# Spreading the expert shares with a DMA broadcast instead of TensorE, and placing the next group's gate ahead of the last expert chunk

### What is the reference?

```python
gate_logits = y @ Wg + bg                          # y = layernorm(x)
weights, selected = top_k(gate_logits, 2)
weights = softmax(weights)
comb = einsum('sbk,sbke->sbe', weights, one_hot(selected, 8))
h = relu(einsum('sbd,edf->sbef', y, W1) + b1)
out = einsum('sbe,sbed->sbd', comb, einsum('sbef,efd->sbed', h, W2) + b2)
out = out + 0.5 * (relu(y @ Ws1 + bs1) @ Ws2 + bs2)
x = x + out
```

### What was edited?

- `spread` and its selection matrix are gone. ScalarE copies the eight unrounded share rows to SBUF, a DMA writes them to DRAM (`shares`), and two DMAs read them back, broadcast to 64 partitions each, for all four chunks at once. `weigh` multiplies by that tile.
- The gate and shared chunk of group i+1 moves from the head of step i+1 to a place ahead of expert chunk 3 of step i, on all engines.
- The transposes of the shares move from behind two output tiles to behind one; expert chunk 0 now comes behind the logits' transposes, not ahead of them.
- `weigh(0)` moves behind the third output eviction of VectorE.

```diff
-        self.pick_expert = sb("pick_expert", [P, z.HC, P], F32R)
...
-        nc.gpsimd.memset(pick[0][:], 1.0)
-        po.then(nc.gpsimd.memset(pick[1][:], 1.0))
-        for k in range(2):
-            po.then(nc.gpsimd.affine_select(out=pick[k][:], ...
-            last = nc.gpsimd.affine_select(out=pick[k][:], ...
...
+        def spread_shares(i, s):
+            width = sum(group_tiles(z, i))
+            sp.wait_ge(comb_ready, i + 1)
+            sp.dma_start(shares[s, :, 0:width], comb_T[:, 0:width]).then_inc(share_saved, 16)
+            wait_unless_first(sp, product_ready, HC * i)
+            sp.wait_ge(share_saved, 16 * i + 16)
+            for e in range(2):
+                sp.dma_start(share[e * HALF:(e + 1) * HALF, :, 0:width],
+                             shares[s].rearrange("(c e) n -> e c n", e=2)[e, :, 0:width].partition_broadcast(HALF)
+                             ).then_inc(share_loaded, 16)
...
                 load_z(i + 3, (r + 1) % 2)
+            spread_shares(i, r % 2)
             if not isinstance(i, int) or i > 0:
                 store(i - 1, (r - 1) % 4)
...  ScalarE
             act.wait_ge(comb_transposed, i + 1)
-            nc.scalar.activation(hid_low[0:COMB, s, SH, 0:width], gate_bank[0:COMB, 0:width], ACT.Copy
+            wait_unless_first(act, share_saved, 16 * i)
+            nc.scalar.activation(comb_T[:, 0:width], gate_bank[EXACT:EXACT + NE, 0:width], ACT.Copy
                                  ).then_inc(comb_ready, 1)
+            nc.scalar.activation(hid_low[0:COMB, s, SH, 0:width], gate_bank[0:COMB, 0:width], ACT.Copy)
...
                 layernorm(i + 2, (r + 2) % 4, (0, 1))
+            if more:
+                gate_and_shared(i + 1, 1 - s)
             relu(3)
...  VectorE
-                dve.wait_ge(weights_spread, HC * i + c + 1)
+                dve.wait_ge(share_loaded, 32 * i + 32)
...
-                                        spread_bank[:, 0:width], ALU.mult).then_inc(product_ready, 1)
+                                        share[:, c, 0:width], ALU.mult).then_inc(product_ready, 1)
...
-            weigh(0)
             lows(2)
...
             output(i - 1, (r - 1) % 4, 2)
+            weigh(0)
             lows(3)
...
+            if more:
+                shared_rest(i + 1, 1 - s)
             weigh(3)
...  TensorE
-            pe.wait_ge(y_low_ready, count_of(i, len(tiles)))
-            hidden(i, s, SH, gate_bank, gate_done)
-            expert_chunk(i, s, 0)
...
             last.then_inc(logits_back, 1)
+            expert_chunk(i, s, 0)
             transposes(0, 1)
             output(i - 1, 1 - s, 0)
-            output(i - 1, 1 - s, 1)
             pe.wait_ge(comb_in_ready, i + 1)
...
             last.then_inc(comb_transposed, 1)
+            output(i - 1, 1 - s, 1)
             transposes(2)
             expert_chunk(i, s, 1)
-            spread(i, s, 0)
             output(i - 1, 1 - s, 2)
             transposes(3)
             expert_chunk(i, s, 2)
-            spread(i, s, 1)
             output(i - 1, 1 - s, 3)
-            spread(i, s, 2)
+            if more:
+                gate_and_shared(i + 1, 1 - s)
             expert_chunk(i, s, 3)
-            spread(i, s, 3)
```

More of the change, by code:

```diff
@@ L115, in gnn_moe_kernel @@
     zbuf = nc.dram_tensor("zbuf", [z.NG * z.GN, z.D], F32, kind="Internal").ap()
+    shares = nc.dram_tensor("shares", [2, z.NE, z.GN], F32, kind="Internal").ap()
     with ExitStack() as ctx:
@@ L134, in gnn_moe_kernel @@
         with ExitStack() as scope:
-            experts(nc, scope, z, t, bank, ident, bn2_rows, ring, ew, zbuf, out)
+            experts(nc, scope, z, t, bank, ident, bn2_rows, ring, ew, zbuf, shares, out)
 def scan_and_edges(nc, scope, z, t, bank, ident, node_affine, attn_rows, bn1, bias_rows, ring, gsum):
@@ L1107, in combine_nodes @@
     iota_i = sb("iota_i", [P, GT, NE], I32)
-    pick = [sb(f"pick{k}", [COMB, HC, P]) for k in range(2)]
-    no_weight = sb("no_weight", [P, HC * P])
     g2, b2 = sb("g2", [P, DC]), sb("b2", [P, DC])
@@ L1400, in split_low @@
                 dve.wait_ge(e_loaded, 16 * LOADS)
-                dve.wait_ge(tables, 4)
+                dve.wait_ge(tables, 3)
                 nc.vector.tensor_scalar(w_out[:, SH, :], w_out[:, SH, :], w_out_scale[:, 0:1], None, ALU.mult
@@ L1417, in split_low @@
             if i == W_OUT + CH + 1:
-                nc.vector.tensor_scalar(ew.pick_expert[:].rearrange("p c m -> p (c m)"), no_weight[:], 0.0, None,
-                                        ALU.mult)
                 o.then(nc.vector.tensor_copy(ew.expert_no[:], iota_i[:]))
-                o.then(nc.vector.tensor_tensor(ew.pick_expert[0:COMB], pick[0][:], pick[1][:], ALU.add))
         nc.vector.memset(flags[:, :, :, 4:], 0.0)
@@ L1425, in _ @@
         nc.vector.memset(ones2[:], 1.0)
-        nc.vector.memset(no_weight[:], 0.0)
         nc.vector.memset(w_out[:, SH, :], 0.0).then_inc(e_set, 1)
@@ L1537, in in_fours, with experts @@
         step(i, i % 4)
-def experts(nc, scope, z, t, bank, ident, bn2_rows, ring, ew, zbuf, out):
+def experts(nc, scope, z, t, bank, ident, bn2_rows, ring, ew, zbuf, shares, out):
     def sb(name, shape, dt=F32):
@@ L1550, in experts @@
     w_in_high, w_in_low, w_out_high, w_out_low = ew.w_in_high, ew.w_in_low, ew.w_out_high, ew.w_out_low
-    b_hidden, expert_no, pick_expert = ew.b_hidden, ew.expert_no, ew.pick_expert
+    b_hidden, expert_no = ew.b_hidden, ew.expert_no
+    EXACT = COMB
     assert NG % 4 == 0
@@ L1568, in experts @@
     y_high, y_low = sb("y_high", [P, 2, DC, GN], F32R), sb("y_low", [P, 2, DC, GN], F32R)
-    logits_T = sb("logits_T", [NE, GN])
+    of_expert = sb("of_expert", [EXACT + NE, GN])
+    logits_T, comb_T = of_expert[0:NE], of_expert[EXACT:EXACT + NE]
+    share = sb("share", [P, HC, GN])
     top, top_at = sb("top", [P, GT, 8]), sb("top_at", [P, GT, 8], U32)
@@ L1574, in experts @@
     chosen = [sb(f"chosen{k}", [P, GT, NE]) for k in range(2)]
-    comb = sb("comb", [P, GT, NE])
     comb_high = sb("comb_high", [P, GT, NE], F32R)
     comb_in = sb("comb_in", [P, GT, P])
+    comb = comb_in[:, :, EXACT:EXACT + NE]
     shared_relu = sb("shared_relu", [P, GN])
@@ L1594, in experts @@
               "comb_ready"))
-    hidden_done, relu_ready, weights_spread, product_ready, hid_high_ready, hid_low_ready = map(
-        sem, ("hidden_done", "hidden_relu_ready", "weights_spread", "product_ready",
-              "hid_high_ready", "hid_low_ready"))
+    share_saved, share_loaded = sem("share_saved"), sem("share_loaded")
+    hidden_done, relu_ready, product_ready, hid_high_ready, hid_low_ready = map(
+        sem, ("hidden_done", "hidden_relu_ready", "product_ready", "hid_high_ready", "hid_low_ready"))
     out_done, out_ready = sem("out_done"), sem("out_ready")
     t_bank, hid_bank, out_bank = bank[0:2], bank[2:4], bank[4:6]
-    gate_bank, spread_bank = bank[6], bank[7]
+    gate_bank = bank[6]
     logits_rows = gate_bank[:, 0:GT * NE].rearrange("p (t e) -> p t e", t=GT)
@@ L1716, in high, with gate_and_shared @@
                                      ACT.Copy).then_inc(y_high_ready, 1)
+        def gate_and_shared(i, s):
+            width = sum(group_tiles(z, i))
+            act.wait_ge(gate_done, i + 1)
+            nc.scalar.activation(logits_T[:, 0:width], gate_bank[0:NE, 0:width], ACT.Identity,
+                                 bias=b_hidden[0:NE, SH:CH]).then_inc(logits_ready, 1)
+            wait_unless_first(act, shared_low, i)
+            nc.scalar.activation(shared_relu[HALF:P, 0:width], gate_bank[HALF:P, 0:width], ACT.Relu,
+                                 bias=b_hidden[HALF:P, SH:CH]).then_inc(shared_ready, 1)
+            act.wait_ge(shared_ready, i + 1)
+            nc.scalar.activation(hid_low[HALF:P, s, SH, 0:width], shared_relu[HALF:P, 0:width], ACT.Copy)
+            nc.scalar.activation(hid_high[HALF:P, s, SH, 0:width], shared_relu[HALF:P, 0:width], ACT.Copy
+                                 ).then_inc(shared_high, 1)
         layernorm(0, 0, range(GT))
@@ L1720, in _ @@
             high(0, 0, tile)
+        gate_and_shared(0, 0)
         def step(i, r):
@@ L1736, in hidden_high @@
                                      ).then_inc(hid_high_ready, 1)
[L1738 to L1748, removed]
             relu(0)
@@ L1838, in low, with shared_rest @@
                                         ).then_inc(y_low_ready, 1)
+        def shared_rest(i, s):
+            width = sum(group_tiles(z, i))
+            dve.wait_ge(shared_high, i + 1)
+            nc.vector.tensor_tensor(hid_high[0:HALF, s, SH, 0:width], shared_relu[HALF:P, 0:width],
+                                    hid_high[HALF:P, s, SH, 0:width], ALU.subtract).then_inc(shared_low, 1)
         def output(i, r, tile):
@@ L1869, in _ @@
         normalise(1, 1, o)
+        shared_rest(0, 0)
         BASE = o.n
@@ L1895, in lows @@
                         low(i + 1, 1 - s, tile)
-            dve.wait_ge(shared_high, i + 1)
```

(5 more changed lines are left out.)

### Where does the old version spend its time?

How to read it: one execution, slowest core, us unless ns; L and a number is a source line. 1 busy time by engine, 2 the same in 40 slices (tenths; PEclk the granted TensorE clock), 3 DMA queues, 4 the chain that set the end, 5 groups by cost and what they waited for, 6 DMA issues and landing times. The chain is left out here.

```text
span 1365.0 us, 16645 instructions
## 1 busy us (share of the span) xinstructions
PE 1203.4 (88%) x5315; PEld 827.3 (61%) x5315; DVE 906.1 (66%) x2392; ACT 650.4 (48%) x1050; POOL 632.7 (46%) x509
## 2 busy tenths in 40 slices
PE   5978889999999957777773799999999999999998
PEld 0312477777787821111112588888888888888886
DVE  7576677767677535667657777777766777777632
ACT  3464655555556505566541543444444444444441
POOL 5698466767777532233323443333434433333321
PEclk9999999999999979899985899999999999999999
DMA  9989488778887668999831222222233332222111
GB/s 348 368 313 316 154 216 153 148 142 146 149 159 138 87 140 257 344 340 328 285 140 63 92 93 93 94 93 93 93 121 105 129 107 92 92 92 85 55 56 48
DMA packets 116224, 217.25 MB, mean 159 GB/s; under 512 B 14650, under 2 KB 19798, under 8 KB 116145
## 3 DMA queue, kind: packets, MB, share of 16 engines
q1 hardware_dynamic: 98224, 173.72, 36.9%
q0 software_dynamic: 17920, 42.61, 17.1%
HBM read 133.69 MB, written 82.62 MB: 158 GB/s over the span
## 5 line engine op out<-in xcount | busy, mean ns | idle before, releaser
L1684 POOL TENSOR_TENSOR hid_low<-work,hid_high 128x512 fp32r<-128x512 f32 (+1 forms) x80 | 107.8, 1348 | 365.6 <-ACT hid_high L1735 365.6
L468 POOL DMA_INDIRECT gsum<-arena,scatter_at x80 | 128.4, 1605 | 86.1 <-issue 85.8
L1986 PE MATMUL bank<-y_high,w_in_high 128*128 128x512 f32 (+1 forms) x400 | 160.0, 400 | 1.4 <-DVE y_low L1835 1.4
L2027 PE MATMUL bank<-w_out_high,hid_high 128*128 128x512 f32 (+1 forms) x395 | 157.6, 399 | 0.7 <-issue 0.7
L1986 PE MATMUL bank<-y_high,w_in_low 128*128 128x512 f32 (+1 forms) x400 | 156.7, 392 | 0.0
L1986 PE MATMUL bank<-y_low,w_in_high 128*128 128x512 f32 (+1 forms) x400 | 156.6, 391 | 0.0
L1486 PE MATMUL bank<-ring,ones 128*1 128x512 f32 (+1 forms) x158 | 85.9, 629 | 47.6 <-DVE ring L1386 47.6
L1282 POOL TENSOR_TENSOR square_sum<-square_sum,z_square 128x512 f32<-128x512 f32 x39 | 59.8, 1534 | 146.3 <-ACT z_square L1314 146.3
L1008 PE MATMUL bank<-w_high,sum_high 128*128 128x512 f32 x320 | 124.8, 390 | 1.1 <-DVE w_low L826 1.1
L1008 PE MATMUL bank<-w_high,sum_low 128*128 128x512 f32 x320 | 125.3, 392 | 0.0
L1008 PE MATMUL bank<-w_low,sum_high 128*128 128x512 f32 x320 | 125.3, 391 | 0.0
(11 more groups left out here) (269 smaller groups left out, 2773.3 us busy)
## 6 DMA issues: line engine op xcount, KB each, us to landing
ring<-in_x SPq DMA_DIRECT2D x55, 1024.0 KB, 9.7
gsum<-zeros SPq DMA_DIRECT2D x20, 1056.0 KB, 12.9
sum_in<-gsum SPq DMA_DIRECT2D x19, 1056.0 KB, 7.7
out<-ring SPq DMA_DIRECT2D x19, 1024.0 KB, 4.3
zbuf<-ring SPq DMA_DIRECT2D x17, 1024.0 KB, 5.4
ring<-zbuf SPq DMA_DIRECT2D x17, 1024.0 KB, 7.6
dst_row<-in_dst SPq DMA_DIRECT2D x39, 128.0 KB, 4.2
ring<-in_x SPq DMA_DIRECT2D x3, 512.0 KB, 3.4
```

The lines of the kernel that those rows point to most:

```text
L468: nc.gpsimd.indirect_dma_start(gsum[:, :], bass.IndirectOffsetOnAxis(ap=scatter_at[:, j % 4, b:b + 1], axis=0), rows_out[:, j % 4, b, :], ...
L1684: nc.gpsimd.tensor_tensor(hid_low[:, s, c, 0:width], product[:, c % 2, 0:width], hid_high[:, s, c, 0:width], ALU.subtract).then_inc(hid_lo ...
L1986: last = nc.tensor.matmul(psum[:, 0:width], w[:, k, c * P:(c + 1) * P], m[:, s, k, 0:width], start=(k == 0 and m is y_high and w is w_in_h ...
L2027: last = nc.tensor.matmul(out_bank[tile % 2][0:n, :], m[:, s, k, at], w[:, k, :], start=(k == SH and m is hid_high), stop=(k == order[-1] ...
```

### What were the times without the change?

| what | value |
|---|---|
| median of 3 runs | 1371.55 us |
| the profiled execution, its own time | 1366.8 us |
| its span in the trace | 1365.0 us |
| TensorE busy, whole span | 1203.4 us (88%) |
| TensorE busy from 800 to 1300 us | all of every 100 us, granted clock 1.00 |
| VectorE busy, each 100 us from 800 to 1300 us | 67.6 to 72.1 us |
| ScalarE busy, the same | 42.9 to 46.6 us |
| GpSimd busy, the same | 37.1 to 42.3 us |
| DMA share, the same | 0.25 to 0.33 |
| longest wait of TensorE from 770 us on | 3.3 us, once, a `spread` matmul for VectorE's `weigh` |

### Did it help?

The edit cost 6.2% of the run time.

The changed kernel takes 1454.56 us, the median of 4 runs (1451.57 to 1457.07), against 1370.65 us for the kernel before in the same comparison: ratio 1.0617, 95% interval 1.0582 to 1.0652. It is about 84 us slower; the forecast was 1358 us.

A forecast was written before the change was run, and what follows sets the result against it. TensorE was taken as the limit: 1371.5 - 18 (spread matmuls) + 2 (shares' transposes) + 4 (pipeline filling) - 1 (selection set-up gone) made about 1358 us, range 1350 to 1371.

The forecast's parts named there:

- The share chain takes 4.3 us ... that is a tie; I allow 0 to 0.3 us a group.: At the shares' transposes: VectorE's chain ready about 7 us in, against TensorE's 7.1 us of work; 2 us lost in all.
- TensorE's side of the sum: Behind the logits' transposes: a chunk of 2.78, transposes of 1.02 and one output tile of 3.27 us, together 7.1 us.
- The clock: From 800 to 1300 us TensorE was taken to have no idle time, at full granted clock.
- the saved matmuls: On TensorE: four spread matmuls of 0.23 us in 20 groups removed, 18.4 us, a little less for the short last group.
- What leaves TensorE leaves the time.: Where the change acts TensorE is the limit, so its removed work shortens the time if nothing arrives late in the new order.
- The broadcast: Shares' DMA round trip: landing 8 to 11 us behind their transposes; VectorE asks after about 10, with some 3 us more.
- the filling of the pipeline: In group 0, without output tiles to hide the round trip: about 4 us more.
- The way to end slower that the prediction named: Round trip of some 15 us stalls weighing; TensorE waits 2 us or more a group: 1397 us; slower given 0.11.

### Why was the prediction wrong?

The main cause is a collision of VectorE and GpSimd that the new order creates. In the changed kernel the chain that turns the gate's logits into shares runs on VectorE just while GpSimd splits a product and multiplies z. VectorE's operations with four to 32 numbers a partition then last until the GpSimd instruction ends (1.05, 2.42, 1.28 and 0.97 us in one group, in place of 0.15 to 0.3 us), the chain takes 8.2 us and not 4.3, and TensorE stands about 3 us in each of 19 groups, 57.5 us in all. With nothing changed but GpSimd's multiplies held back until the chain is done, the kernel took 1380.20 us, 1.0099 times the kernel before, in place of 1.0617 times. With the new order alone and the shares still spread by TensorE, it took 1.0592 times. The Trainium skill, in "SBUF — State Buffer", section "SBUF: two separate sides", states that the two engines share a port pair as an exclusive lock, held for a whole instruction: by a GpSimd operation, or by a VectorE operation in a two-port mode or, against a GpSimd operation that reads SBUF, with two SBUF inputs. By that rule the traces agree: the ends fall together to within 0.05 us, and a reciprocal of the same size, at 1113.06, lasted only 0.18 us beside a running multiply. The `weight` of 1.28 us has one tensor as input; in which mode it ran no trace shows.

**"The share chain takes 4.3 us ... that is a tie; I allow 0 to 0.3 us a group."** This is the step that failed. TensorE's side of the sum, its work between the logits' and the shares' transposes, was right (7.1 us forecast, 7.5 measured), and so was the start of the chain, some 2 us after the logits' transposes. But 4.3 us is not a property of the chain; it is what the chain took when GpSimd had almost finished. The warning stood in the trace before: the two comparisons `chosen` took 1.27 us together, 0.29 us where GpSimd rests, and GpSimd's 5.52 us of multiplies ended just then. What was allowed 2 us was 57.5 us.

**The clock.** I took the granted clock for a constant 1.00. With TensorE standing it was lost in places. In the changed kernel, by stretch (length; busy us and instructions of TensorE, its weight loads, VectorE, ScalarE and GpSimd; granted clock, DMA share, GB/s):

```profile
1039.00:1041.00 2.00, 0.30 (x2) 0.00 (x0) 1.04 (x13) 0.00 (x0) 2.00 (x2) 1.00 0.39 150
1041.00:1043.00 2.00, 0.00 (x0) 0.00 (x0) 1.77 (x12) 1.61 (x3) 0.28 (x1) 0.86 0.00 0
1043.00:1045.00 2.00, 1.58 (x6) 1.48 (x7) 1.99 (x6) 0.34 (x1) 0.00 (x0) 0.50 0.01 4
1045.00:1047.00 2.00, 2.00 (x6) 1.53 (x6) 0.16 (x1) 0.83 (x2) 0.00 (x0) 0.50 0.05 8
1047.00:1049.00 2.00, 2.00 (x6) 1.56 (x5) 0.00 (x0) 0.00 (x0) 0.00 (x0) 0.50 0.37 84
1049.00:1051.00 2.00, 2.00 (x12) 1.67 (x11) 0.96 (x2) 0.53 (x1) 0.00 (x0) 0.93 1.04 232
```

After about 4 us without work it ran at 0.50 (1.2 of 2.4 GHz) for some 6 us, with starts of 6 matmuls in 2 us, and 12 once it had risen again. The six 100 us stretches from 800 to 1400 us had 0.98, 0.95, 0.91, 0.93, 0.95 and 0.98; what is missing from 1.00 comes to 30 us, which bounds the loss from above. With the collision gone, five such stretches missed 5 us. The sum then closes roughly: the saved matmuls, the waits at the shares' and at the logits' transposes and the clock make -18.4 + 57.5 + 18.8 + at most 30 = at most 88 us, against 84.8 us between the two spans. By the group it closes better: before, groups followed one another at 30.57 us; less 0.92 us of spread matmuls, and with one group's waits of 3.24 and 0.83 us, that makes 33.7 us. The changed kernel's logits' transposes at 1104.76 and 1138.59 are 33.83 us apart, with the clock at 1.00 between them; from 1069.31 to 1104.76, 35.45 us, it was 0.95.

**"What leaves TensorE leaves the time."** This failed too, and would have kept the forecast from coming true without any collision. With GpSimd held back the kernel is still 14 us above the kernel before, and taking the DMA round trip off as well changed nothing that can be told (1.0089 against 1.0099). Nor did the spread matmuls cost anything like 18.4 us in the new order: with them, and GpSimd held back, it took 1.0127 times, against 1.0099 with the broadcast. With the broadcast and GpSimd held back, TensorE waits 18.5 us in 19 groups for ScalarE's evictions of the next gate chunk, as much as the spread matmuls had taken, and the period is nearly the old one, 30.4 us a group, from one start of the shares' chain to the next:

```profile
1038.43 0.39 DVE L1919 MAX8 top<-bank 128x8 f32<-128x8 f32 x4
...
1068.87 0.39 DVE L1919 MAX8 top<-bank 128x8 f32<-128x8 f32 x4
```

A path of weighing, evictions and layer norm over VectorE and ScalarE has taken over. That this path then sets the time is read from the chain of waits; no run shortened it. The 14 us stand elsewhere. At each of the two turns of the loop over groups, the next chain starts 35.8 and 35.7 us after the last one, since VectorE stands 5.3 and 5.2 us with nothing that it waits for; TensorE waits 3.8 and 3.6 us there, most of the 10.3 us of waits that are left at the shares' transposes. And while the pipeline fills, the second and third chains start 32.9 and 32.0 us after the ones ahead, against 27.6 and 30.3 us before.

**The broadcast.** Shares were to land 8 to 11 us behind their transposes; they landed after 9.9 us, and the filling of the pipeline, put at 4 us, shows as one wait of 4.6 us. With the round trip taken off, the changed kernel went only from 1.0617 to 1.0551 times. The way to end slower that the prediction named, a late round trip of some 15 us that stalls the weighing, was therefore the wrong one for this order. Of the old order its mechanism would have been right: with the broadcast alone, in the old order, the kernel took 1.0393 times the kernel before, VectorE waiting 52.0 us for the broadcasts, though the round trip took about 10 us and not 15. The two losses do not add (1.0592 and 1.0393 alone, 1.0617 together), since the moved order hides the round trip.

### What carries over to other kernels?

A duration read from a trace is known only beside what ran at the same time: before a chain of small VectorE operations is moved, look at what GpSimd does in its new place, since each of them may last as long as a whole GpSimd instruction (1.0 to 1.3 us here). Where a chain is on the path, let the other engine's bulk work wait for its end; here one wait was worth some 70 us. And when the full engine is relieved, work out the period of the next path round the other engines first: here 0.92 us a group left TensorE and the period fell from 30.57 to 30.4 us.

### What did the runs show of the hardware that was not expected?

At each of the two turns of the loop over groups VectorE stood 5.3 us with nothing that it waited for, just ahead of the chain (the run with GpSimd held back):

```profile
1007.84 0.39 DVE L1919 MAX8 top<-bank 128x8 f32<-128x8 f32 x4 [5.31 <-issue]
```

Before the change VectorE waited 3.98 us for ScalarE at this point of every group that was looked at, at loop turns too, and no gap shows beside it; it may have hidden there. The new order puts that wait ahead of the turn, so that the gap falls on the chain; this is read from the traces and was not tried apart. TensorE then stood 3.8 us, and its clock fell.

GpSimd is held up too: its four multiplies took 5.52 us before and 5.00 us after. The time went to the third of them, 1.75 us from 1120.30 on, which began while VectorE's subtraction on 64x512 ran (1119.79 to 1120.89); that one took 1.10 us, and 0.69 us in the changed kernel. A DMA write of 16 KB to DRAM landed in 1.46 us, and reading it back as 1 MB over 128 partitions took about 7 us, longer than the 5.4 us of the 1 MB load of x.
